# Narrow attention on 32-row matmuls, with the row maxima in spare columns of q

### What is the reference?

```python
q, k, v = ((x @ w + b).reshape(b, t, H, HD).transpose(0, 2, 1, 3) for w, b in ...)   # H = 16, HD = 8
scores = einsum('bhqd,bhkd->bhqk', q, k) / sqrt(HD)        # first: + causal mask
attn = softmax(scores, axis=-1)
out = einsum('bhqk,bhkd->bhqd', attn, v).transpose(0, 2, 1, 3).reshape(b, t, d) @ wo + bo
```

### What does the change do?

The score matmuls read a head's 32 rows of q and k where they lie in `qkt`, in place of 128 rows of a zero-padded copy. The maxima, split into two bf16 parts, are written into columns 24 and 25 of each head in `q_parts`, which is double-buffered and gets these columns cleared by DVE before q is transposed for the row scores. Once a group's maxima are there, its q is transposed again with them, and ACT copies all 128 rows into `q_shifted`, which the second scores read. `q_alone`, its clearing on GpSimd and DVE, and all its DMAs are gone. The sync engine now only starts the remaining weight loads, near the beginning of the first attention. In the causal attention the two masks of a pair of row scores come after both score matmuls instead of one after each.

```diff
-        self.q_parts = sb("q_parts", [P, TILES, HEADS, QUAD], BF16)
+        self.q_parts = sb("q_parts", [P, 2, TILES, HEADS, QUAD], BF16)
...
-        self.q_alone = sb("q_alone", [P, 2, HEADS, SEQ], BF16)
+        self.q_shifted = sb("q_shifted", [P, GROUPS, SEQ], BF16)
...
-        self.max_parts = sb("max_parts", [P, GROUPS, TILES, GH, 2], BF16)
-        self.max_t = sb("max_t", [2 * GH, GROUPS, SEQ], BF16)
...
             self.steps = {0: "norm", 3: "xn", 4: "xt", 6: "proj0", 7: "proj1", 9: "proj2", 10: "proj3", 11: "high",
-                          12: "low", 14: "parts0", 15: "parts1", 17: "parts2", 18: "parts3", 19: "place",
+                          12: "low", 14: "parts0", 15: "parts1", 17: "parts2", 18: "parts3",
...
-        @block.sync
-        def _(sp):
-            def step(stage, name, t, b):
-                if name == "place":
-                    stage.after(sp, "parts3")
-                    alone = s.q_alone[:, b, :, :].rearrange("p (g j) t -> p g j t", j=GH)
-                    for j in range(GH):
-                        rows = slice(QUAD * j, QUAD * (j + 1))
-                        sp.dma_start(alone[rows, :, j, :], s.qkt[rows, b, :, 0, :]).then_inc(s.q_alone_ready.sem, 16)
-                elif name[:3] == "max":
-                    g = int(name[3:])
-                    stage.after(sp, name)
-                    for j in range(GH):
-                        first = QUAD * j + 3 * HD8
-                        sp.dma_start(s.q_alone[first:first + 2, b, GH * g + j, :],
-                                     s.max_t[2 * j:2 * j + 2, g, :]).then_inc(s.max_placed[g].sem, 16)
-
-            def before():
-                stage = s.stage("before", 0)
-                sp.wait_ge(s.cleared[0].sem, 1)
-                step(stage, "place", 0, 0)
-                step(stage, "max0", 0, 0)
-                sp.wait_ge(s.cleared[1].sem, 1)
-                if causal:
-                    core.load_rest(sp)
-
-            def turn(t, b, kind):
-                stage = s.stage(kind, t)
-                for i in range(N * GH):
-                    for name in s.slot(i, kind):
-                        ahead = name == "place" or name == "max0"
-                        step(stage, name, t + 1 if ahead else t, 1 - b if ahead else b)
-
-            over_turns(sp, before, turn, lambda: None)
+        if causal:
+            @block.sync
+            def _(sp):
+                sp.wait_ge(s.ready.sem, 2)
+                core.load_rest(sp)
...
-            nc.gpsimd.memset(s.q_parts[:, :, :, 3 * HD8:], 0.0)
+            nc.gpsimd.memset(s.q_parts[:, :, :, :, 3 * HD8:], 0.0)
             nc.gpsimd.memset(s.k_parts[:, :, :, 3 * HD8:3 * HD8 + 2], 1.0)
             nc.gpsimd.memset(s.k_parts[:, :, :, 3 * HD8 + 2:], 0.0).then_inc(s.ready.sem, 1)
-            nc.gpsimd.memset(s.q_alone[:, 0, :, :], 0.0).then_inc(s.cleared[0].sem, 1)
...
-            def split_maxima(chain, t, g):
+            def split_maxima(chain, t, b, g):
 
                 dve.wait_ge(s.row_max.sem, s.row_max.at(t, (g + 1) * TILES * 2))
                 maxima = s.neg_max[:, g, :, :]
-                chain.link(nc.vector.tensor_copy(s.max_parts[:, g, :, :, 0], maxima))
-                nc.vector.tensor_tensor(s.max_parts[:, g, :, :, 1], maxima, s.max_parts[:, g, :, :, 0],
-                                        ALU.subtract).then_inc(s.max_ready.sem, 1)
+                high, low = (s.q_parts[:, b, :, GH * g:GH * (g + 1), 3 * HD8 + r] for r in range(2))
+                chain.link(nc.vector.tensor_copy(high, maxima))
+                nc.vector.tensor_tensor(low, maxima, high, ALU.subtract).then_inc(s.max_ready.sem, 1)
...
                 elif name == "low":
-                    for a, (parts, first) in enumerate(((s.q_parts, HD8), (s.k_parts, 2 * HD8))):
+                    nc.vector.memset(s.q_parts[:, b, :, :, 3 * HD8:3 * HD8 + 2], 0.0)
+                    for a, (parts, first) in enumerate(((s.q_parts[:, b], HD8), (s.k_parts, 2 * HD8))):
...
                 for name in s.FRONT:
                     step(chain, stage, name, 0, 0)
-                nc.vector.memset(s.q_alone[:, 1, :, :], 0.0).then_inc(s.cleared[1].sem, 1)
                 if causal:
                     dve.wait_ge(core.x_rest.sem, 16)
...
                 elif name[:3] == "max":
                     stage.drain(act, name)
-                    nc.scalar.activation(s.max_t[:, int(name[3:]), :], PB[0:2 * GH, STAGE, 0:SEQ],
+                    nc.scalar.activation(s.q_shifted[:, int(name[3:]), :], PB[:, STAGE, 0:SEQ],
                                          ACT.Copy).then_inc(s.stage_read.sem, 1)
...
-            def row_scores(t, b, n, first):
+            def row_scores(stage, t, b, n, first):
 
                 g, c, half = n // (2 * TILES), n // 2 % TILES, n % 2
                 if n == 0:
-                    pe.wait_ge(s.q_alone_ready.sem, s.q_alone_ready.at(t, 16 * GH))
+                    stage.after(pe, "parts3")
                 if n >= 2 or not first:
                     pe.wait_ge(s.row_max.sem, s.row_max.at(t, n - 1))
                 keys = P * (c + 1) if causal else SEQ
                 for h in range(2):
-                    bank = n % 2 * 2 + h
-                    last = nc.tensor.matmul(PS[:, bank, 0:keys],
-                                            s.q_alone[:, b, GH * g + 2 * half + h, c * P:(c + 1) * P],
-                                            s.qkt[:, b, g, 1, 0:keys], start=True, stop=not causal)
-                    if causal:
-                        last = nc.tensor.matmul(PS[:, bank, keys - P:keys], ident_b[:, :], core.mask[:, :],
+                    j = 2 * half + h
+                    rows = slice(QUAD * j, QUAD * (j + 1))
+                    last = nc.tensor.matmul(PS[:, n % 2 * 2 + h, 0:keys], s.qkt[rows, b, g, 0, c * P:(c + 1) * P],
+                                            s.qkt[rows, b, g, 1, 0:keys], start=True, stop=not causal)
+                if causal:
+                    for h in range(2):
+                        last = nc.tensor.matmul(PS[:, n % 2 * 2 + h, keys - P:keys], ident_b[:, :], core.mask[:, :],
                                                 start=False, stop=True)
                 last.then_inc(s.row_scores.sem, 1)
...
                     for c in range(TILES):
-                        last = nc.tensor.transpose(PB[0:2 * GH, STAGE, c * P:(c + 1) * P],
-                                                   s.max_parts[:, g, c, :, :].rearrange("p j r -> p (j r)"),
-                                                   ident_b[:, :])
+                        last = nc.tensor.transpose(
+                            PB[:, STAGE, c * P:(c + 1) * P],
+                            s.q_parts[:, b, c, GH * g:GH * (g + 1), :].rearrange("p h r -> p (h r)"), ident_b[:, :])
...
             def turn(t, b, kind):
                 stage = s.stage(kind, t)
                 for n in range(N):
                     g, u = n // nu, n % nu
-                    if u == 0:
-                        pe.wait_ge(s.max_placed[g].sem, s.max_placed[g].at(t, 16 * GH))
+                    if u == 0 and g == 0:
+                        pe.wait_ge(s.stage_read.sem, stage.base)
+                    elif u == 0:
+                        stage.after(pe, f"max{g}")
                     for j in range(GH):
                         i = GH * n + j
+                        rows = slice(QUAD * j, QUAD * (j + 1))
                         if i >= 2 or kind != "first":
                             pe.wait_ge(s.exp_done.sem, s.exp_done.at(t, i - 1))
                         for k, q0, at, width in units[u]:
                             last = nc.tensor.matmul(PS[:, ST + j % 2, at:at + width],
-                                                    s.qkt[:, b, g, 1, k * P:(k + 1) * P],
-                                                    s.q_alone[:, b, GH * g + j, q0:q0 + width], start=True, stop=True)
+                                                    s.qkt[rows, b, g, 1, k * P:(k + 1) * P],
+                                                    s.q_shifted[rows, g, q0:q0 + width], start=True, stop=True)
                         last.then_inc(s.scores.sem, 1)
...
```

More of the change, by code:

```diff
@@ L172, in __init__ @@
             self.steps = {0: "norm", 3: "xn", 6: "xt", 8: "proj0", 10: "proj1", 12: "proj2", 14: "proj3", 15: "high",
-                          16: "low", 19: "parts0", 21: "parts1", 23: "parts2", 25: "parts3", 26: "place",
+                          16: "low", 19: "parts0", 21: "parts1", 23: "parts2", 25: "parts3",
                           35: "out0", 38: "out1", 41: "out2", 44: "out3", 46: "attn", 51: "wo", 52: "y_norm",
@@ L180, in __init__ @@
         self.ready = sig("ready")
-        self.cleared = sig("cleared0"), sig("cleared1")
         self.stage_written, self.stage_read = sig("stage_written"), sig("stage_read")
@@ L186, in __init__ @@
         self.low_ready = sig("low_ready", 2)
-        self.q_alone_ready = sig("q_alone_ready", 16 * GH)
```

(29 more changed lines are left out.)

### Where does the old version spend its time?

How to read it: one execution, slowest core, us unless ns; L and a number is a source line. 1 busy time by engine, 2 the same in 40 slices (tenths; PEclk the granted TensorE clock), 3 DMA queues, 4 the chain that set the end, 5 groups by cost and what they waited for, 6 DMA issues and landing times. The chain is left out here.

```text
span 2469.2 us, 42438 instructions
## 1 busy us (share of the span) xinstructions
PE 2012.4 (81%) x12552; PEld 1019.1 (41%) x12714; DVE 1722.5 (70%) x3996; ACT 1061.2 (43%) x1981; POOL 640.8 (26%) x1122
## 2 busy tenths in 40 slices
PE   3687888867648988888888989847998989979996
PEld 1344444435524444444444445322233333327774
DVE  4477767747636776877778776847888888844666
ACT  0454545533314433334333433303666666644342
POOL 1122222211124544544444545520000000000000
PEclk9899989978859999999999999966999999989998
DMA  2400000000012222222222212100000000000000
GB/s 51 107 11 11 10 11 10 10 1 0 0 39 65 65 53 53 63 52 61 55 58 51 60 50 65 40 0 10 12 8 10 9 9 9 9 1 5 8 8 13
DMA packets 91639, 72.01 MB, mean 29 GB/s; under 512 B 22113, under 2 KB 89313, under 8 KB 91489
## 3 DMA queue, kind: packets, MB, share of 16 engines
q1 hardware_dynamic: 91488, 70.25, 11.7%
HBM read 8.60 MB, written 2.10 MB: 4 GB/s over the span
## 5 line engine op out<-in xcount | busy, mean ns | idle before, releaser
L482 ACT ACTIVATE last_probs<-banks 128x512 f32<-128x512 f32 x512 | 282.3, 594 | 161.9 <-PE banks L638 127.4
L361 DVE TENSOR_REDUCE last_neg_max<-banks 128x2 f32<-128x1024 f32 x256 | 309.4, 1221 | 56.9 <-PE banks L548 52.8
L1477 ACT ACTIVATE wide_probs<-banks 128x512 f32<-128x512 f32 (+1 forms) x384 | 200.9, 524 | 338.3 <-PE banks L1577 334.7
L1326 DVE TENSOR_REDUCE wide_neg_max<-banks 128x1 f32<-128x128 f32 (+3 forms) x512 | 229.7, 470 | 82.0 <-PE banks L1499 70.3
L482 ACT ACTIVATE first_probs<-banks 128x512 f32<-128x512 f32 (+1 forms) x384 | 190.4, 523 | 194.1 <-PE banks L638 188.3
L361 DVE TENSOR_REDUCE first_neg_max<-banks 128x2 f32<-128x256 f32 (+3 forms) x256 | 204.2, 821 | 85.6 <-PE banks L552 84.0
L1341 DVE RECIPROCAL wide_inverse<-banks 128x128 f32<-128x128 f32 x256 | 241.3, 946 | 8.8 <-PE banks L1522 8.6
L1577 PE MATMUL banks<-wide_q,wide_k 128*128 128x512 bf16 (+2 forms) x1016 | 205.4, 305 | 9.3 <-DMA wide_q<-wide_max_t 6.8
L1511 PE MATMUL banks<-wide_probs,wide_v 128*64 128x512 f32 (+3 forms) x1024 | 183.9, 460 | 3.2 <-POOL wide_probs L1301 3.2
L638 PE MATMUL banks<-last_q_alone,last_qkt 128*128 128x512 bf16 x483 | 167.7, 389 | 23.0 <-ACT last_probs L482 8.7
L548 PE MATMUL banks<-last_qkt,last_q_alone 128*128 128x512 bf16 x490 | 156.5, 399 | 26.0 <-DVE last_neg_max L361 15.1
(11 more groups left out here) (266 smaller groups left out, 3727.9 us busy)
## 6 DMA issues: line engine op xcount, KB each, us to landing
wide_q<-wide_part_high SPq DMA_DIRECT2D x128, 128.0 KB, 2.4
wide_k<-wide_part_high SPq DMA_DIRECT2D x256, 64.0 KB, 2.0
wide_q<-wide_part_low SPq DMA_DIRECT2D x128, 64.0 KB, 2.0
wide_k<-wide_part_low SPq DMA_DIRECT2D x128, 64.0 KB, 2.0
first_q_alone<-first_qkt SPq DMA_DIRECT2D x32, 128.0 KB, 2.6
last_q_alone<-last_qkt SPq DMA_DIRECT2D x32, 128.0 KB, 2.5
first_q_alone<-first_max_t SPq DMA_DIRECT2D x128, 2.0 KB
wide_q<-wide_max_t SPq DMA_DIRECT2D x128, 2.0 KB
```

What stands on the lines that cost most here:

```text
L361: nc.vector.tensor_reduce(s.neg_max[:, g, c, 2 * half:2 * half + 2], PS[:, bank:bank + 2, 0:keys], AX.X, ALU.max, negate=True).then_inc(s. ...
L482: nc.scalar.activation(s.probs[:, n % KEPT * GH + j, 0:width], PS[:, ST + j % 2, 0:width], ACT.Exp, scale=scale).then_inc(s.exp_done.sem, 1)
L1326: nc.vector.tensor_reduce(s.neg_max[:, p, c, a:a + 1], PS[:, n % 2, 0:P * (c + 1)], AX.X, ALU.max, negate=True).then_inc(s.row_max.sem, 1)
L1477: nc.scalar.activation(s.probs[:, sub, 0:width], PS[:, ST + i % 2, 0:width], ACT.Exp, scale=scale).then_inc(s.exp_done.sem, 1)
```

### How long did it take before?

| | |
|---|---|
| time, median of 3 runs | 2472.7 us |
| the profiled execution | span 2469.2 us; its own time is not listed apart from the three runs |
| busy over the span | PE 2012.4 us (81%), DVE 1722.5 us (70%), ACT 1061.2 us (43%), POOL 640.8 us (26%) |
| first attention | about 5 to 520 us; stretch 300 to 500 us: PE 166.01, DVE 141.81, ACT 105.69 us, granted clock 0.94 |
| last attention | about 1640 to 2200 us; stretch 1763 to 1826 us (about a turn): PE 57.34, DVE 55.11, ACT 41.54 us, granted clock 1.00 |
| start of the last attention | 1660 to 1690 us: PE 16.05 us busy, granted clock 0.50 |

### Did it help?

The edit cost 1.7% of the run time.

2518.86 us after (median of 4 runs, 2514.93 to 2535.3), 2478.49 us before on the same chip (median of 4): the ratio is 1.0172, 95% interval 1.0129 to 1.0214. The kernel became 1.7% slower. The profiled execution of after is its longest, 2535.3 us with a span of 2533.6, so the two traces lie 64.4 us apart where the medians lie 40 apart.

The account below looks back on a forecast made before the run. PE was taken to bound both attentions until DVE binds. From 2472.7 us, 30 (waits, clock) and 24 (last attention) came off and 16 (first attention) was added: 2435 us, range 2375 to 2500.

Parts of the forecast that it names:

- The step that failed: Score matmuls in both attentions: a 32-row matmul streams as many columns as before, so alone it gains nothing.
- a little granted clock regained: Counted with the removed waits at the two attentions' starts, together about 30 us won.
- Overlap: Last attention: a pair's two row-score matmuls on different rows overlap, 0.2 us for each of 32 pairs, 6 us a turn.
- Changes of form: Switches between 32-row and 128-row matmuls, perhaps 0.1 us each: half the last attention's overlap gain, 6 us a first-attention turn.
- Removed waits: PE's waits for placement transfers at both attentions' starts: 18.6 and 5.5 us, 8.9 and 4.2 us; about 30 us with clock.
- DVE as the next limit: Both attentions' steady turns: what PE gains counts until DVE binds, some 10% lower.
- The slower rival: Both attentions: each change between 32-row and 128-row matmuls costs 0.17 us, 192 us less 80 and 30, 2555 us; chance about 0.2.

### Why was the prediction wrong?

The prediction said 2435 us, with 2375 to 2500 as its range, and named drains at changes of form as the way to a slower kernel. Measured were 2518.86 us.

**The main cause is TensorE's clock, which the prediction left out.** With 32-row score matmuls the granted clock of the turns fell from 0.93 to 0.75 in the first attention and from 0.99 to 0.83 in the last; at 1.2 GHz they spent 431 us in place of 73. A line through six turns of each attention, a turn's length against its time at 1.2 GHz, gives about a third of a us lost per us at that level, so (431 - 73) x 0.33 = 118 us more as an estimate, of which the turns, 43 and 36 us longer, show 79; the rest would be won back at full clock or is error of the lines. The same kernel with its score matmuls widened to 128 rows took 2435.57 us at a clock of 0.938, and with changes of form put back into it 2482.02 us at 0.939. In the same order and without overlap between the row scores of a pair, 32-row matmuls took 2785.61 us, with turns at 0.55 and 0.72, and 64-row ones 2531.08 us, with turns at 0.84 and 0.92. The section "What's actually happening" of the page "TensorE: Matmul & The Clock Gate" of the Trainium skill says that the gate follows how busy the engine has been recently. The traces here add to that: with 32-row matmuls that could not overlap, PE was busy 626 of 656 us and its clock was 0.55, so busy time as the profile counts it is not what the clock went by.

**The step that failed** is the sentence that a 32-row matmul "gains nothing" alone, because it streams as many columns. It looked at duration, which is right at full clock (0.38 us for 512 columns in both forms), and took the clock of before, 0.94 to 1.00, over to the new matmuls; its sum even counted on "a little granted clock regained". In its place came the loss of clock told above, a term that the sum doesn't have. The zeros that the old kernel multiplied by were no waste to the clock.

**Overlap**: right as a mechanism. The prediction took 0.2 us for each pair of row scores on different rows. Score matmuls on different row groups do start within 0.01 us of each other. In the last attention a turn at full clock comes, by such lines, to 64.3 us with 32-row matmuls kept from overlapping and to 60.8 in the changed kernel: 3.5 us a turn, 28 us in all, as an estimate. The forecast was 48 us before the changes of form.

**Changes of form**: I took 0.1 us each; the timeline shows 0.09 us at full clock and 0.14 at half, and some 950 of them cost 46 us in the kernel with 128-row score matmuls. The changed kernel makes about 620 more of them than the old one, 30 us by that price, which is about what overlap brings in the last attention. The forecast was 24 us won in the last attention and 16 lost in the first, a net 8 us. At full clock a turn of the last attention comes to 60.8 us by its line against 62.5 to 62.7, some 14 us won over eight turns; in the first the two kernels can't be told apart (55 us by its line, 55.5 to 56.9 in the old turns with least time at half). So the mechanism stood, and its size was a little too good. The section "Tiling Modes" of the page "TensorEngine Tiling (Array Packing)" of the Trainium skill says that a mode switch drains TensorE; the step of 0.147 us to another form, against 0.056 within one, agrees.

**Removed waits**: 30 us forecast, where the rows add up to 37. In the traces the first attention's turns begin 9 us earlier in the changed kernel, and the stretch between the two attentions' turns is 8 us shorter. The whole change without its narrow matmuls was 40 us faster than before (2435.57 against 2475.78 us). Its trace puts the 42 us between the spans at 11 us ahead of the first attention's turns, 16 us in them, 14 us between the attentions and 2 us in the last's turns, with 1 us lost behind them. So 25 us are of the kind that was forecast. The 16 us are not in the forecast; masks after both scores and no transfers are the candidates, and no run parts them.

**DVE as the next limit**: the prediction put it some 10% below PE; in the last attention's stretch it was 55.11 against 57.34 us, 4%. The outcome doesn't hang on it, for DVE did the same work in the longer turns (403 and 407 us).

**The slower rival** of the prediction (each change 0.17 us, 2555 us) gave the right sign for the wrong reason: a change cost 0.05 us net and 0.09 in the timeline, and the time was lost to the clock.

### What carries over to other kernels?

Before cutting a matmul's rows to save work that costs no time, look at the granted clock of the stretch: on this kernel 128-row matmuls over zero padding kept 0.93 to 0.99, and 32-row ones gave 0.75 to 0.83 with PE busier than before. Set each turn's length against its time at the half level; if the line through them ends at the old pace, the loss is the clock. Count the changes of form between neighbours in PE's order, 0.09 us each at full clock, and set them against the overlap. Here the gain lay in the transfers and clearings that went away and in the new order (40 us together), which needn't be tied to narrow matmuls.

### What did the runs show of the hardware that was not expected?

- The width of the matmuls moves the clock at equal columns and order: 0.55 and 0.72 in the turns of the two attentions with 32-row score matmuls that don't overlap, 0.84 and 0.92 with 64 rows.
- Turns of one program with the same work took 70 us with 15 us at half clock and 107 us wholly at it (last attention, 32-row matmuls that don't overlap).
- The half level can last nearly through an attention with PE 95% busy (626 of 656 us at 0.55).
- A change between 128-row and 32-row matmuls costs 0.09 us at full clock, 0.14 us at half. About 60 more of them a turn left the clock at 0.97 and 0.99 among full-row score matmuls. Among narrow ones, 128-row matmuls added with some 50 changes a turn came with 0.62 in place of 0.75 in the first attention and 0.87 in place of 0.83 in the last; narrow matmuls added without changes came with 0.71 and 0.78.
